# The last 24 units of an attention phase: alternating heads, one ring of seven banks, one block of products

## The chip, the cores and the metric

One program runs on one core of one Trainium2 chip. The metric is the device time of one execution in microseconds, as the median of three runs. The profile comes from one execution on the same core, taken by the hardware profiler.

## The reference

Two blocks follow one another, each with a layer norm, an attention or state-space part and a mixture of experts. The change lies in the first attention, over 4096 tokens of 256 channels with 16 heads of 16 channels:

```python
xd = (x @ W_down).reshape(b, t, h, s)
keys = jnp.einsum('bthk,hik->bthi', xd, tokeys) * scale
queries = jnp.einsum('bthk,hik->bthi', xd, toqueries) * scale
values = jnp.einsum('bthk,hik->bthi', xd, tovalues)
dot = jnp.einsum('bqhs,bkhs->bhqk', queries, keys)
attn = jax.nn.softmax(dot, axis=-1)
out = jnp.einsum('bhqk,bkhs->bqhs', attn, values).reshape(b, t, e)
return out @ W_unify + b_unify
```

All 16 heads take all 4096 x 4096 scores, in float32.

## The kernel before

The program is a sequence of phases, each a block with one instruction stream per engine; the streams are written out by hand and are tied by semaphores. The attention phase (`attention_phase`) works on two heads at a time. A head pair takes 8 rounds, one for each chunk of 512 queries (`NQ`), and a round takes 16 units (`U`), each for 256 keys: 8 pairs, 64 rounds, 1024 units. The loop `halves` runs over 4 values of `i`, each with 16 rounds `r` (`HALF`) of 16 units `u`; `last` marks the last `i`.

A unit has four parts.

- **Score tiles** (`score_tile`, L1161): for each of the two heads and each of two key tiles of 128 keys, TensorE multiplies keys with queries into a bank of 128 x 512 scores. Head 0 lies in rows 0 to 49 of the operands, head 1 in rows 64 to 113: 48 rows hold the channels in split precision, two more subtract each query's maximum. The tiles are counted through the phase by `count`, and tile n lies in bank n modulo 3 (`ST`, `NB` = 3).
- **Exponentials** (`exps`, L1236): ScalarE turns each tile into 128 x 512 probabilities in SBUF. `PR` holds those of four units.
- **Output products** (`pv_part`, L1171): TensorE multiplies the probabilities with values extended by a column of ones, into one bank (`OP`) that gathers a round. The source has 8 products in a unit, one for each head, key tile and half of the queries; the trace shows two matmuls for each, so that a unit has 16.
- **Maxima** (`max_part`, L1155, and VectorE's reductions, L1266 and L1273): a first pass of scores, for the maxima of queries that come 24 units later (`LEAD`). They use the four banks of `SA`.

So in a unit `u` TensorE makes the score tiles of unit u + 1, ScalarE exponentiates them, and TensorE takes the products of unit u - 1. The order on TensorE inside a unit: maximum (head 0), tile (head 1), maximum, tile, then maximum (head 1), tile (head 0), twice. The products are put in by `BLOCKS`: in even units a block of 8 matmuls after the second tile and one after the fourth, in odd units one block of 16 after the third tile. A score tile n waits until the exponential n - 3 has freed its bank (`used`), the products of a unit wait for its exponentials, and the exponentials wait until the products of three units back are done, since they write over their probabilities.

At the end of a round ScalarE copies the gathered outputs to SBUF (`copy_parts`, L1232) after the fourth exponential of the next round's first unit, and SyncE stores them; TensorE's products of that round's first unit wait for the copy. For each next round SyncE loads the rows of negated maxima that VectorE and GpSimd have made (`load_max_rows`, L1044 and L1051); TensorE's first tile of a round waits for them (`mrow_loaded`).

The last 24 units of the phase, from unit 8 of the last but one round, have no maxima to make (`has_max` is false): TensorE's stream there has only tiles and products in the same order, and `SA` lies idle. During them SyncE and GpSimd already prepare the first chunks of the next phase (`outs.load_rows`, `outs.load_recips`, `outs.normalise`, L1345). That phase begins when every engine has ended this one.

Of the kernel before, what the change touches and what calls it, by code (L numbers as in the profile page):

```python
# [14 lines left out]
P = 128  # L15
# [4 lines left out]
CH = 512  # L20
# [945 lines left out]
def attention_phase(nc, q_scratch, k_scratch, v_scratch, max_scratch, den_scratch, recip_scratch, att_scratch, DISP, lead, outs,  # L966
# [10 lines left out]
    with Phase(nc, "attention") as ph:  # L977
# [40 lines left out]
        def count(i, r, u, t):  # L1018
            return FIRST + i * TILES + r * ROUND + 4 * u + t

        def halves(body):
            for i in range(NP // 2):
                body(i, i == NP // 2 - 1)
# [125 lines left out]
        def _(pe):  # L1149
# [8 lines left out]

            def score_tile(h, b, c, kt, used, bank_n):
                pe.wait_ge(st_free, used)  # L1160
                nc.tensor.matmul(ST[bank_n][:, :], KOP[b][64 * h:64 * h + ROWS + 2, kt * P:(kt + 1) * P],  # L1161
                                 QOP[b][64 * h:64 * h + ROWS + 2, c * CH:(c + 1) * CH], start=True, stop=True)\
                    .then_inc(st_ready, 1)

            def pv_part(b, u, exps, key_tiles):
# [8 lines left out]
                if j == 1:  # L1174
                    mm.then_inc(pv_done, 1)

            def unit(i, r, u, last):
# [14 lines left out]
                for half in range(2):  # L1192
                    for j in range(2):
                        if has_max:
                            max_part(half, j, sb_, sc, s_unit, g * U + u + LEAD)
                        if has_tiles:
                            t = 2 * half + j
                            n = count(i, r, u, t)

                            used = n + 1 if (r, u, t) != (0, 0, 0) else n + NB  # L1200
                            score_tile(1 - half, tb, tc, 2 * t_unit + j, used, bank(r, u, t))
                        if (half, j) in BLOCKS[u % 2] and (g or u):
# [12 lines left out]
            for t in range(FIRST):  # L1215
                score_tile(1 - t // 2, 0, 0, t % 2, t + 1, t % NB)

            def body(i, last):
                for r in range(HALF):
                    for u in range(U):  # L1220
                        unit(i, r, u, last)

# [4 lines left out]
        def _(act):  # L1227
# [5 lines left out]

            def exps(tile, n, bank_n):
                act.wait_ge(st_ready, n + 1)
                nc.scalar.activation(PR[:, tile, :], ST[bank_n][:, :], ACT.Exp).then_inc(st_free, 1)  # L1236

            def body(i, last):
                for r in range(HALF):
                    g = i * HALF + r  # L1240
                    for u in range(U):
                        for t in range(4):
                            if not (last and r == HALF - 1 and u == U - 1):
                                if t == 0:
                                    if g or u > 2:
                                        act.wait_ge(pv_done, g * U + u - 2)
                                exps((u + 1) % 4 * 4 + t, count(i, r, u, t), bank(r, u, t))
                            if u == 0 and t == 3 and g:
# [3 lines left out]
            for t in range(FIRST):  # L1252
                exps(t, t, t % NB)
            halves(body)
# [1249 lines left out]
```

## Time and profile before

| | |
|---|---|
| median of three runs | 3711.96 us (3710.63 to 3713.05) |
| profiled execution: span from its first to its last instruction | 3708.1 us, the only time the page gives of it |
| TensorE (PE) busy | 3608.8 us, 97% |
| VectorE (DVE) busy | 3199.3 us, 86% |
| ScalarE (ACT) busy | 2643.1 us, 71% |
| exponentials, 4096 | 2142.4 us busy, 597 ns each |
| mean granted clock of TensorE | 0.988 |

Busy time is the union of an engine's instructions. The instructions of ScalarE and the matmuls of TensorE overlap their neighbours in the trace, so that the mean duration of one is longer than the distance from one to the next. PEld is TensorE's loading of weights, SP is SyncE; a `q` after an engine's name is its instruction queue. In a timeline, neighbours of one kind are merged into one row with a count; idle time stands behind it, with what ended it.

### The profile page before, as it was taken

How to read it: one execution, taken by the hardware profiler on the slowest of the kernel's cores; microseconds unless marked ns; L12 is line 12 of the kernel's file. 1: busy time of each engine (PE TensorE's matmuls, PEld its weight loads, DVE VectorE, ACT ScalarE, POOL GpSimd, SP SyncE). 2: the span in 40 equal slices, each digit the busy share in tenths (PEclk: the TensorE clock that was granted, in tenths of full speed). 3: DMA queues.
4: the chain of work that ended last, by engine and by line, in shares of the span. 5: the costliest groups of instructions: out<-in, count | busy, mean ns of one | idle time of the engine just before them, and what ended most of it. 6: DMA issues, size and time to landing. Idle time of an engine off the chain costs nothing. (4 is left out here: it accounts for less than half of the span.)

```text
span 3708.1 us, 77955 instructions
## 1 busy us (share of the span) xinstructions
PE 3608.8 (97%) x31342; PEld 2065.1 (56%) x31342; DVE 3199.3 (86%) x4508; ACT 2643.1 (71%) x4950; POOL 367.6 (10%) x329
## 2 busy tenths in 40 slices
PE   7899999999999999999999999999998989999998
PEld 6587544444444444444444444444445668888887
DVE  6656899999999999999999999999975757766664
ACT  2455699888888898888989888989896442223332
POOL 0133100000000000000000000000002203403323
PEclk9899999999999999999999999999999999999999
DMA  4920322022022022112112202211012000122332
GB/s 133 256 41 18 113 21 29 4 30 26 7 23 33 6 21 24 19 9 30 24 7 26 27 6 24 33 7 7 4 31 84 34 2 27 56 97 63 82 85 39
DMA packets 297388, 149.13 MB, mean 40 GB/s; under 512 B 216097, under 2 KB 275559, under 8 KB 294480
## 3 DMA queue, kind: packets, MB, share of 16 engines
q1 hardware_dynamic: 284752, 133.61, 19.5%
q0 software_dynamic: 12288, 10.70, 1.7%
q8 instruction: 240, 3.93, 0.4%
q14 instruction: 108, 0.88, 0.1%
HBM read 86.44 MB, written 63.83 MB: 41 GB/s over the span
## 5 line engine op out<-in xcount | busy, mean ns | idle before, releaser
L1236 ACT ACTIVATE probs<-attention_scores_t_sums 128x512 f32<-128x512 f32 x4096 | 2142.4, 597 | 244.5 <-PE attention_scores_t_sums L1161 241.4
L1161 PE MATMUL attention_scores_t_sums<-q_operand,k_operand 50*128 50x512 f32 x2048 | 703.1, 443 | 7.9 <-ACTq L1251 6.1
L1155 PE MATMUL attention_scores_q_sums<-attention_k_operand,attention_q_operand 48*128 48x512 f32 x2048 | 701.2, 439 | 0.3
L1161 PE MATMUL attention_scores_t_sums<-attention_q_operand,attention_k_operand 50*128 50x512 f32 x2048 | 700.2, 443 | 0.0
L1155 PE MATMUL attention_scores_q_sums<-k_operand,q_operand 48*128 48x512 f32 x1952 | 669.9, 440 | 0.2
L1273 DVE TENSOR_REDUCE max_parts<-attention_scores_q_sums 128x1 f32<-128x512 f32 x1008 | 640.0, 672 | 1.1 <-PE attention_scores_q_sums L1155 1.1
L1273 DVE TENSOR_REDUCE attention_max_parts<-attention_scores_q_sums 128x1 f32<-128x512 f32 x992 | 630.0, 672 | 0.0
L1266 DVE TENSOR_REDUCE max_parts<-attention_scores_q_sums 128x2 f32<-128x1024 f32 x504 | 606.8, 1204 | 5.1 <-PE attention_scores_q_sums L1155 5.0
L1171 PE MATMUL attention_o_psum_sums<-probs,v_heads 128*32 128x256 f32 x8192 | 602.1, 388 | 0.0
L1171 PE MATMUL attention_o_psum_sums<-probs,attention_v_heads 128*32 128x256 f32 x8192 | 600.6, 388 | 0.0
L1266 DVE TENSOR_REDUCE attention_max_parts<-attention_scores_q_sums 128x2 f32<-128x1024 f32 x496 | 598.1, 1206 | 0.9 <-PE attention_scores_q_sums L1155 0.6
L1155 PEld LDWEIGHTS attention_scores_q_sums<-attention_k_operand,attention_q_operand 48*128 48x128 f32 x2048 | 320.0, 184 | 390.7 <-issue 119.3
L1155 PEld LDWEIGHTS attention_scores_q_sums<-k_operand,q_operand 48*128 48x128 f32 x1952 | 306.6, 185 | 370.4 <-issue 114.4
L1161 PEld LDWEIGHTS attention_scores_t_sums<-attention_q_operand,attention_k_operand 50*128 50x128 f32 x2048 | 335.1, 184 | 19.6 <-ACT probs L1236 17.5
L1161 PEld LDWEIGHTS attention_scores_t_sums<-q_operand,k_operand 50*128 50x128 f32 x2048 | 337.3, 184 | 10.9 <-ACTq L1251 6.3
L1171 PEld LDWEIGHTS attention_o_psum_sums<-probs,v_heads 128*32 128x32 f32 x8192 | 187.5, 108 | 276.4 <-issue 148.5
L1171 PEld LDWEIGHTS attention_o_psum_sums<-probs,attention_v_heads 128*32 128x32 f32 x8192 | 187.7, 108 | 274.3 <-issue 142.5
L1130 POOL TENSOR_TENSOR attention_neg_max_split<-attention_neg_max,attention_zero 128x8 fp32r<-128x8 f32 x63 | 12.7, 201 | 2310.3 <-DVE attention_neg_max L1280 2310.3
L2007 ACT ACTIVATE mlp_silu<-mlp_gate_sums,mlp_b_gate 128x512 f32<-128x512 f32 x64 | 44.2, 690 | 197.0 <-PE mlp_gate_sums L119 192.8
L119 PE MATMUL experts_out_sums<-experts_w_low,experts_hidden_high 128*128 128x256 f32 x512 | 144.9, 283 | 0.0
L119 PE MATMUL experts_out_sums<-experts_w_high,experts_hidden_high 128*128 128x256 f32 x512 | 143.7, 281 | 0.0
L119 PE MATMUL experts_out_sums<-experts_w_high,experts_hidden_low 128*128 128x256 f32 x512 | 143.7, 281 | 0.0
(331 smaller groups left out, 4674.8 us busy)
## 6 DMA issues: line engine op xcount, KB each, us to landing
expert_rows<-attention_empty_rows SPq DMA_DIRECT2D x16, 516.0 KB, 6.1
v_scratch<-value_chunk SPq DMA_DIRECT2D x16, 512.0 KB, 5.4
w_whole<-in_L_ffn_ew SPq DMA_DIRECT2D x8, 1024.0 KB, 6.7
experts_w_whole<-in_L_ffn_ew SPq DMA_DIRECT2D x8, 1024.0 KB, 5.5
q_operand<-q_scratch SPq DMA_DIRECT2D x24, 256.0 KB, 4.8
k_operand<-k_scratch SPq DMA_DIRECT2D x24, 256.0 KB, 6.4
attention_q_operand<-q_scratch SPq DMA_DIRECT2D x24, 256.0 KB, 4.8
attention_k_operand<-k_scratch SPq DMA_DIRECT2D x24, 256.0 KB, 6.6
```

The source lines that it names most:

```text
L119: mm = nc.tensor.matmul(out, lhs[l], rhs[r], start=first and n == 0, stop=last and n == 2)
L1130: nc.gpsimd.tensor_tensor(MS[par][:, :, 0, :], NEG[:, :, :], ZERO[:, :, :], ALU.add).then_inc(msplit, 1)
L1155: nc.tensor.matmul(SA[:, (2 * h + j) * CH:(2 * h + j + 1) * CH], QOP[b][64 * h:64 * h + ROWS, qt * P:(qt + 1) * P], KOP[b][64 * h:64 * h + ...
L1161: nc.tensor.matmul(ST[bank_n][:, :], KOP[b][64 * h:64 * h + ROWS + 2, kt * P:(kt + 1) * P], QOP[b][64 * h:64 * h + ROWS + 2, c * CH:(c + 1 ...
L1171: mm = nc.tensor.matmul(OP[64 * h + 32 * side:64 * h + 32 * side + 32, :], VH[b][:, 2 * u + j, h, :], PR[:, u % 4 * 4 + 2 * (1 - h) + j, s ...
L1236: nc.scalar.activation(PR[:, tile, :], ST[bank_n][:, :], ACT.Exp).then_inc(st_free, 1)
L1266: nc.vector.tensor_reduce(MPART[par][:, 0, u // 4, first:first + 2], SA[:, 0:2 * CH].rearrange("p (j k) -> p j k", j=2), AX.X, ALU.max).th ...
L1273: nc.vector.tensor_reduce(MPART[par][:, 1, u // 4, first + j:first + j + 1], SA[:, (2 + j) * CH:(3 + j) * CH], AX.X, ALU.max).then_inc(sa_ ...
L2007: nc.scalar.activation(G[m % 2], GP[m % 2][:, :], ACT.Silu, bias=BG[:, m:m + 1])\
```

## The change

The 24 units without maxima get a function of their own on TensorE, `unit_after_maxima`; all other units run as before.

- The four score tiles of a unit come first, alternating between the heads: head 1, head 0, head 1, head 0; the first two take the unit's first key tile, the others its second.
- They go round seven banks: the four of `SA`, then the three of `ST`. A tile waits for the exponential seven tiles back; the first four go into `SA` without such a wait, and before them TensorE waits once until every reduction of maxima is done (`sa_free`).
- The 16 products of a unit then follow in one block.
- ScalarE takes the tiles in the new order from the new banks and writes each to the place in `PR` where the products look for it.

```diff
@@ -1018,6 +1018,18 @@
         def count(i, r, u, t):
             return FIRST + i * TILES + r * ROUND + 4 * u + t
 
+        END_R, END_U = HALF - 1 - LEAD // U, U - LEAD % U
+        END_TILE = count(NP // 2 - 1, END_R, END_U, 0)
+        END_BANKS = NB + 4
+
+        def after_maxima(last, r, u):
+            return last and (r, u) >= (END_R, END_U)
+
+        def end_tile(n):
+
+            k = (n - END_TILE) % END_BANKS
+            return SA[:, k * CH:(k + 1) * CH] if k < 4 else ST[(END_TILE + k - 4) % NB][:, :]
+
         def halves(body):
             for i in range(NP // 2):
                 body(i, i == NP // 2 - 1)
@@ -1156,9 +1168,9 @@
                                  KOP[b][64 * h:64 * h + ROWS, key:key + CH], start=True, stop=True)\
                     .then_inc(sa_ready, 1)
 
-            def score_tile(h, b, c, kt, used, bank_n):
+            def score_tile(h, b, c, kt, used, out):
                 pe.wait_ge(st_free, used)
-                nc.tensor.matmul(ST[bank_n][:, :], KOP[b][64 * h:64 * h + ROWS + 2, kt * P:(kt + 1) * P],
+                nc.tensor.matmul(out, KOP[b][64 * h:64 * h + ROWS + 2, kt * P:(kt + 1) * P],
                                  QOP[b][64 * h:64 * h + ROWS + 2, c * CH:(c + 1) * CH], start=True, stop=True)\
                     .then_inc(st_ready, 1)
 
@@ -1173,6 +1185,21 @@
                                               start=(u == 0 and j == 0), stop=(u == U - 1 and j == 1))
                 if j == 1:
                     mm.then_inc(pv_done, 1)
+
+            def unit_after_maxima(i, r, u):
+                t_round, t_unit = r + (u + 1) // U, (u + 1) % U
+                if t_round < HALF and t_unit == 0:
+                    pe.wait_ge(mrow_loaded[t_round % 2], i * (64 * NQ) + 64 * (t_round // 2 + 1))
+                if (r, u) == (END_R, END_U):
+                    pe.wait_ge(sa_free, 4 * NP * NQ * U + 4)
+                if t_round < HALF:
+                    for e in range(4):
+                        n = count(i, r, u, e)
+                        used = NB if n < END_TILE + 4 else NB + n - END_BANKS + 1
+                        score_tile(1 - e % 2, t_round // NQ % 2, t_round % NQ, 2 * t_unit + e // 2, used, end_tile(n))
+                if u == 1:
+                    pe.wait_ge(o_copied, i * HALF + r)
+                pv_part((r - (u == 0)) // NQ % 2, (u - 1) % U, count(i, r, u - 2, 3) + 1, (0, 1))
 
             def unit(i, r, u, last):
                 g = i * HALF + r
@@ -1198,7 +1225,7 @@
                             n = count(i, r, u, t)
 
                             used = n + 1 if (r, u, t) != (0, 0, 0) else n + NB
-                            score_tile(1 - half, tb, tc, 2 * t_unit + j, used, bank(r, u, t))
+                            score_tile(1 - half, tb, tc, 2 * t_unit + j, used, ST[bank(r, u, t)][:, :])
                         if (half, j) in BLOCKS[u % 2] and (g or u):
                             if u == 1 and g:
                                 pe.wait_ge(o_copied, g)
@@ -1213,12 +1240,15 @@
             pe.sem_inc(mrow_loaded[0], 64)
             pe.sem_inc(sa_ready, 4 * LEAD)
             for t in range(FIRST):
-                score_tile(1 - t // 2, 0, 0, t % 2, t + 1, t % NB)
+                score_tile(1 - t // 2, 0, 0, t % 2, t + 1, ST[t % NB][:, :])
 
             def body(i, last):
                 for r in range(HALF):
                     for u in range(U):
-                        unit(i, r, u, last)
+                        if after_maxima(last, r, u):
+                            unit_after_maxima(i, r, u)
+                        else:
+                            unit(i, r, u, last)
 
             halves(body)
             pv_part(1, U - 1, count(NP // 2 - 1, HALF - 1, U - 2, 3) + 1, (0, 1))
@@ -1231,9 +1261,9 @@
                 act.wait_ge(pv_done, units)
                 nc.scalar.copy(O4[par][:, :], OP[:, :]).then_inc(o_copied, 1)
 
-            def exps(tile, n, bank_n):
+            def exps(tile, n, scores):
                 act.wait_ge(st_ready, n + 1)
-                nc.scalar.activation(PR[:, tile, :], ST[bank_n][:, :], ACT.Exp).then_inc(st_free, 1)
+                nc.scalar.activation(PR[:, tile, :], scores, ACT.Exp).then_inc(st_free, 1)
 
             def body(i, last):
                 for r in range(HALF):
@@ -1244,13 +1274,17 @@
                                 if t == 0:
                                     if g or u > 2:
                                         act.wait_ge(pv_done, g * U + u - 2)
-                                exps((u + 1) % 4 * 4 + t, count(i, r, u, t), bank(r, u, t))
+                                n = count(i, r, u, t)
+                                if after_maxima(last, r, u):
+                                    exps((u + 1) % 4 * 4 + t % 2 * 2 + t // 2, n, end_tile(n))
+                                else:
+                                    exps((u + 1) % 4 * 4 + t, n, ST[bank(r, u, t)][:, :])
                             if u == 0 and t == 3 and g:
                                 copy_parts(r % 2, (g - 1) // 2, g * U)
 
             act.sem_inc(st_free, NB)
             for t in range(FIRST):
-                exps(t, t, t % NB)
+                exps(t, t, ST[t % NB][:, :])
             halves(body)
             copy_parts(0, NP * NQ // 2 - 1, NP * NQ * U)
 
```

## Rows read from the trace of the kernel before

**Rows 1.** the page's head: span of the profiled execution.
```profile
span 3708.1 us, 77955 instructions
```

**Rows 2.** busy us (instructions) of PE, PEld, DVE, ACT, POOL; clock; DMA share; GB/s.
```profile
2655.00:2709.00 54.00, 54.00 (x560) 24.05 (x562) 54.00 (x72) 48.61 (x95) 0.40 (x2) 1.00 0.07 5
2754.80:2809.60 54.80, 54.80 (x498) 23.58 (x494) 1.70 (x4) 48.53 (x95) 9.85 (x6) 1.00 0.19 43
```

**Rows 3.** waits from 2755 to 2809: total us, times, longest.
```profile
PEld attention_scores_t_sums L1161 <- ACT probs L1236: 17.5, 55, 0.4
ACT probs L1236 <- PE attention_scores_t_sums L1161: 4.9, 22, 0.3
```

**Rows 4.** timeline: start, us, engine, line, count, idle before; a period, and the last.
```profile
2755.41 2.56 ACT L1236 ACTIVATE probs<-attention_scores_t_sums 128x512 f32<-128x512 f32 x5 [0.27 <-PE attention_scores_t_sums L1161]
...
2758.14 1.58 ACT L1236 ACTIVATE probs<-attention_scores_t_sums 128x512 f32<-128x512 f32 x3 [0.17 <-PE attention_scores_t_sums L1161]
2758.44 1.07 PE L1171 MATMUL attention_o_psum_sums<-probs,attention_v_heads 128*32 128x256 f32 x16
2759.44 0.81 PE L1161 MATMUL attention_scores_t_sums<-attention_q_operand,attention_k_operand 50*128 50x512 f32 x3
2760.19 0.64 PE L1171 MATMUL attention_o_psum_sums<-probs,attention_v_heads 128*32 128x256 f32 x8
...
2805.72 2.56 ACT L1236 ACTIVATE probs<-attention_scores_t_sums 128x512 f32<-128x512 f32 x5 [0.27 <-PE attention_scores_t_sums L1161]
```

**Rows 5.** timeline of ACT inside the run of five that begins at 2755.41.
```profile
2755.41 0.60 ACT L1236 ACTIVATE probs<-attention_scores_t_sums 128x512 f32<-128x512 f32 x1 [0.27 <-PE attention_scores_t_sums L1161]
...
2756.86 1.11 ACT L1236 ACTIVATE probs<-attention_scores_t_sums 128x512 f32<-128x512 f32 x2
```

**Rows 6.** the page's group of all exponentials: busy us, mean ns, idle before.
```profile
L1236 ACT ACTIVATE probs<-attention_scores_t_sums 128x512 f32<-128x512 f32 x4096 | 2142.4, 597 | 244.5 <-PE attention_scores_t_sums L1161 241.4
```

**Rows 7.** timeline: VectorE's last maxima, and pairs on TensorE.
```profile
2752.68 1.27 DVE L1273 TENSOR_REDUCE max_parts<-attention_scores_q_sums 128x1 f32<-128x512 f32 x2
2752.94 0.50 PE L1155 MATMUL attention_scores_q_sums<-attention_k_operand,attention_q_operand 48*128 48x512 f32 x1
2752.94 0.49 PE L1161 MATMUL attention_scores_t_sums<-attention_q_operand,attention_k_operand 50*128 50x512 f32 x1
2753.28 0.40 PE L1161 MATMUL attention_scores_t_sums<-attention_q_operand,attention_k_operand 50*128 50x512 f32 x1
...
2753.40 0.18 PEld L1155 LDWEIGHTS attention_scores_q_sums<-attention_k_operand,attention_q_operand 48*128 48x128 f32 x1 [0.17 <-DVE max_parts L1273]
...
2754.84 0.97 PE L1161 MATMUL attention_scores_t_sums<-attention_q_operand,attention_k_operand 50*128 50x512 f32 x3
2755.01 1.27 DVE L1273 TENSOR_REDUCE max_parts<-attention_scores_q_sums 128x1 f32<-128x512 f32 x2
```

**Rows 8.** timeline of ACT around the copy of the outputs.
```profile
2776.11 0.42 ACT L1232 COPY o_sides<-attention_o_psum_sums 128x256 f32<-128x256 f32 x1
2776.43 0.60 ACT L1236 ACTIVATE probs<-attention_scores_t_sums 128x512 f32<-128x512 f32 x1
```

**Rows 9.** SyncE's issue of maxima rows; DMA share, 40 slices, 2757 to 2772.
```profile
2758.56 5.89 SPq L1051 DMA_DIRECT2D attention_q_operand<-max_scratch  x4
...
DMA  0020000013224299011300902211502010000000
```

**Rows 10.** timeline of the exit: POOL, PE, ACT.
```profile
2792.18 2.37 POOL L1345 TENSOR_TENSOR attention_t<-attention_t,recip_rows 128x1024 f32<-128x1024 f32 x1 [0.16 <-DMA recip_rows<-recip_scratch]
...
2807.28 2.37 PE L1171 MATMUL attention_o_psum_sums<-probs,attention_v_heads 128*32 128x256 f32 x40
...
2807.64 0.63 ACT L1236 ACTIVATE probs<-attention_scores_t_sums 128x512 f32<-128x512 f32 x1
```

**Rows 11.** as rows 2, around a fall of the granted clock.
```profile
2829.80:2833.40 3.60, 1.39 (x8) 1.06 (x6) 3.34 (x6) 2.25 (x5) 3.29 (x2) 1.00 1.06 411
2833.40:2836.90 3.50, 3.50 (x10) 2.74 (x9) 3.47 (x9) 1.54 (x4) 1.45 (x1) 0.51 0.54 82
```

## The prediction

> **What bounds the kernel now.** I read the page's span first, then the busy time of each engine in two stretches, then the waits and the timeline of the last one. The span is 3708.1 us [rows 1]. The page gives no other time of that execution; the median of the runs, 3711.96 us, is 3.9 us more, and I carry every difference over to the median unchanged.
>
> The change touches 24 units of 1024. They begin where VectorE's maxima end: VectorE is busy for 54.0 of 54.0 us in a stretch before, and for 1.7 us of the 54.8 us from 2754.8 to 2809.6 [rows 2]. In that last stretch no engine is truly full. ScalarE is busy for 48.5 of 54.8 us. TensorE reads as busy throughout, but its matmuls overlap; the waits say how it stands: its weight loads for score tiles stood 55 times, 17.5 us in all, until an exponential was done, and ScalarE stood 22 times, 4.9 us in all, until a score tile was done [rows 3]. Each waits for the other, because three banks hold only three tiles between them. The bound is this round trip.
>
> The period shows it. Runs of 5 and 3 exponentials alternate with gaps of 0.27 and 0.17 us; the run that begins at 2755.41 comes again at 2805.72, 11 periods of two units later, so two units take 4.574 us, one takes 2.287 [rows 4].
>
> **What ScalarE could do.** Inside a run of five, the first exponential ends at 2755.41 + 0.60 = 2756.01 and the fifth at 2756.86 + 1.11 = 2757.97 [rows 5]. Four more in 1.96 us: 0.49 us each. The gap in the busy time understates what is lost, since the first after a stop cannot overlap its forerunner. Four exponentials back to back are 1.96 us, 0.33 us less than a unit takes now. No run here is longer than about five, so I bound the step in a long one: from below by the start-to-start distance inside the run, (2756.86 - 2755.41)/3 = 0.483; from above by busy time over count for all exponentials, 2142.4/4096 = 0.523 [rows 6], where the starts of runs are counted in. I take 0.49, the distance between ends, because ends cannot drift from the true rate.
>
> Here the Trainium skill speaks against the change. Its page "ScalarE: Activation LUTs", section "What ACT_TABLE_LOAD costs", gives an ACTIVATE with immediate operands 186 ns plus 0.833 ns an element, and says that neighbours overlap by about 93 ns: an estimate of 0.52 us for 512 elements. With that step the change would gain 2.7 us less than by the rows' 0.49. The run of five contradicts it so far, but five is short; the case has a place among the rivals, priced by rows.
>
> **The change, part by part.**
>
> *Seven banks.* A tile waits for the exponential seven tiles back instead of three. From TensorE's wake after an exponential to the next exponential of the new tile there lies under 1.3 us (the exponential 0.60, then some 0.6 from matmul to ScalarE, 2754.84 to 2755.41 [rows 7]); three steps cover 1.47 us but leave nothing for the products that stand between, seven cover 3.4 us. So ScalarE is fed as long as TensorE's work of a unit is under 1.96 us.
>
> *TensorE's unit.* A block of 16 products holds TensorE 1.00 us before the next score tile (2758.44 to 2759.44); three tiles in a row take 0.75 us before the next product (2759.44 to 2760.19) [rows 4]. Now two heads alternate. What a pair costs shows where a maximum's matmul and a score tile of the other head start together: both at 2752.94, the next tile 0.34 us later [rows 7], so two tiles take one tile's place. Four tiles are two such steps: 0.53 us (three tiles less one step of 0.22) to 0.67 us (two of 0.34). The unit takes TensorE 1.5 to 1.7 us, below ScalarE's 1.96: ScalarE is the bound. Were pairs not to overlap, four tiles are 0.97 to 1.14 us, the unit 1.97 to 2.14.
>
> *The added wait at the entrance.* Before its first tile the new unit waits until VectorE has reduced every maximum, for four of the seven banks are the maxima's. Now the two tiles after 2754.84 go out at once; they will wait for the end of the two reductions, 2755.01 + 1.27 = 2756.28 [rows 7]. TensorE wakes 0.05 us after such an end (2752.68 + 0.67 = 2753.35, weight load at 2753.40 [rows 7]); I take 0.1 with the second wait that stands there. Queued behind it: four tiles and 16 products. The next exponential then starts at 2756.38 + 0.57 = 2756.95 and ends at 2757.55. Before, it ended at 2756.50. This costs 1.05 us once.
>
> *The copy of the outputs, once in the stretch.* It stands between two exponentials and holds the next one back by 0.32 us (2776.11 to 2776.43 [rows 8]). Now ScalarE has gaps that hide it; later it has none: 0.3 us more. TensorE's products of the following unit wait for it, some 1.4 us, while ScalarE has four tiles ready (1.96 us) and TensorE needs 1.0 for the products and 0.6 to the first new exponential: some 0.3 us is left over, so I cost it at nothing; without that cover each tenth is paid.
>
> *The last round's maxima rows.* SyncE issues them from 2758.56 to 2764.45, and transfers of that stretch end by slice 33 of 40, at about 2769.4 [rows 9]. TensorE will ask for them 28 tiles into the stretch. The 28th exponential starts near 2756.95 + 27 x 0.49 = 2770.2, and the first tile of that round is needed at 2770.7; from 2769.4 it needs 0.6 us. 0.7 us is left: nothing, but not by much.
>
> *The exit.* The last products follow the last exponential. Now 40 of them run in one piece of 2.37 us from 2807.28 to 2809.65, 1.38 us after the last exponential's end (2807.64 + 0.63 = 2808.27) [rows 10]; then only 16 are left, 1.07 us [rows 4] plus 0.05. Gain 0.25. GpSimd has been done since 2792.18 + 2.37 = 2794.55 [rows 10], so nothing else is late there.
>
> **The sum.** The stretch holds 93 exponentials, the first at 2755.41 either way. Before: the last ends at 2808.27. After: the second ends at 2757.55, 91 more at 0.49 make 44.6, the copy 0.3: 2802.45. That is 5.8 us earlier, with the exit 6.1. What follows is released by the last products and moves with them. 3711.96 - 6.1 = **3705.9 us**. With 0.483 the gain is 6.7, with 0.523 it is 3.1.
>
> **The rivals.**
>
> 1. *ScalarE does not hold 0.49 in a long run* but 0.523 [rows 6]: gain 3.1, 3708.9. For it: no long run in the trace. Against it: equal end distances inside the runs of five.
> 2. *TensorE becomes the bound*: the alternating tiles do not overlap, since both are score tiles with two waits between them. At the upper end, 23 units at 2.14 instead of 1.96 cost 4.1 us: gain 2.0, 3710.0. Against it: the pairs of rows 7.
> 3. *Slower: TensorE's granted clock falls to its lower level*, 1.2 GHz. In the stretch it is 1.00; it fell to 0.51 from 2833.4 after 3.6 us in which TensorE was busy for 1.39 [rows 11]. The change puts a pause of under 1 us at the entrance and one of 1.4 us at the copy, and overlapped pairs leave more idle time in each unit. At half the clock a unit of 1.66 takes 3.3 us, 1.35 more than forecast. The gain is gone after 5 such units; all 23 give 3711.96 - 6.1 + 31 = 3737. Against it: no pause is as long as the one before 2833, and TensorE still works over 75% of each unit.
> 4. *The gain does not arrive*: the next phase waits for transfers that do not move, or the granted clock's few falls behind the stretch land worse: gain about 1, 3711. Against it: its first chunks are ready at 2794.55 [rows 10].
> 5. *More is gained*: with 0.483 and an earlier wake at the entrance, 6.8, and 1 us from falls of the clock that land better: 3704.2.
>
> **How the numbers follow.** Forecast 0.60 (own range 3704.6 to 3707.2), rivals 1: 0.12, 2: 0.08, 3: 0.05, 4: 0.05, 5: 0.10. The range 3703.8 to 3709.2 holds the forecast, 1 and 5, 0.82 together; 2 to 4 lie outside. Within 0.2%, or 7.4 us, a measurement of this kernel can hardly tell a change from none (the three runs differ by 2.4 us), and the forecast lies just inside. Faster by more than that: a sixth of the forecast's share and over half of rival 5, with an allowance for terms that I took too carefully, 0.22. Slower by more: rival 3, 0.05. The same: 0.73.
>
> **What would show it.** ScalarE's exponentials in one unbroken run from about 2757 to the copy, and from there to the end, at 0.49; one gap of 0.9 to 1 us before it, released by a score tile; TensorE's tiles starting in pairs, its waits now for exponentials alone; the last products ending at about 2803.6. Wrong: gaps in ScalarE at every unit (2), a step over 0.5 (1), a clock under 1.00 in the stretch (3), a stretch 6 us shorter and a span that is not (4).

## The result and the profile after

The kernel after takes 3705.87 us (median of 21 runs, 3699.85 to 3710.44), the kernel before beside it 3710.96 us (21 runs, 3704.74 to 3715.0). The ratio is 0.9986, 95% interval 0.998 to 0.9993: 5.1 us are gained, by the interval 2.6 to 7.4. The forecast was 3705.9 us, 6.1 us less than the 3711.96 from which it started.

The span is 3700.0 us where it was 3708.1 [rows 1]. Not all of this is the change. I compare one stretch of time in both traces, called the stretch from here on: from the start of the exponential of the last tile made before the 24 units (2755.41 in [rows 4]) to the start of the phase's last copy of outputs. The page's head after:

```profile
span 3700.0 us, 77956 instructions
```

The two ends of the stretch, in the timeline of after:

```profile
2753.70 0.60 ACT L1266 ACTIVATE probs<-attention_scores_t_sums 128x512 f32<-128x512 f32 x1 [0.26 <-PE attention_scores_t_sums L1173]
...
2799.19 1.48 ACT L1266 ACTIVATE probs<-attention_scores_q_sums 128x512 f32<-128x512 f32 x1
2800.72 1.07 PE L1183 MATMUL attention_o_psum_sums<-probs,attention_v_heads 128*32 128x256 f32 x16 [0.89 <-ACT probs L1266]
2801.92 0.37 ACT L1262 COPY o_sides<-attention_o_psum_sums 128x256 f32<-128x256 f32 x1 [1.25 <-PE attention_o_psum_sums L1183]
```

and this is its end before, not shown so far:

```profile
2809.77 0.37 ACT L1232 COPY o_sides<-attention_o_psum_sums 128x256 f32<-128x256 f32 x1 [1.50 <-PE attention_o_psum_sums L1171]
```

After: 2801.92 - 2753.70 = 48.22 us. Before: 2809.77 - 2755.41 = 54.36. The stretch gives 6.14 of the 8.1 us. Another 1.7 lie ahead of it, in code that the change does not touch (2753.70 against 2755.41), and 0.2 behind. In the profiles of this study that start of the stretch lies anywhere from 2752.8 to 2757.9: what lies ahead varies by nearly as much as the change is worth. What lies behind it, from the last copy to the end of the span, takes 896.8 to 904.0 us in them. So the stretch is the instrument below, and single times say little.

The busy times of two parts of the stretch, on either side of the copy in its middle, answer to [rows 2] (columns as there):

```profile
2755.00:2772.00 17.00, 17.00 (x184) 7.57 (x180) 0.00 (x0) 16.79 (x36) 0.29 (x2) 1.00 0.16 7
2773.00:2800.00 27.00, 26.56 (x292) 11.93 (x292) 0.00 (x0) 27.00 (x57) 9.48 (x4) 1.00 0.27 82
```

ScalarE is busy for 27.00 of 27.00 us in the second, and in the first it lacks 0.21 us at the left edge alone: it no longer stops. That alone does not make it the bound, since TensorE reads as busy for 17.00 of 17.00 us; the even ends below and the run with half an exponential show that it is. The granted clock is 1.00. The waits from 2755.5 to 2801 have no row of ScalarE but that edge, where [rows 3] had 22:

```profile
PEld attention_scores_q_sums L1173 <- ACT probs L1266: 6.7, 20, 0.4
PEld attention_scores_t_sums L1173 <- ACT probs L1266: 5.5, 16, 0.4
...
PEld attention_o_psum_sums L1183 <- ACT o_sides L1262: 1.6, 1, 1.6
...
ACT probs L1266 <- PE attention_scores_q_sums L1173: 0.9, 1, 0.9
```

The entrance, in the timeline (start, us, engine, line, count, idle before):

```profile
2754.61 0.73 PE L1173 MATMUL attention_scores_q_sums<-attention_q_operand,attention_k_operand 50*128 50x512 f32 x4 [0.99 <-DVE max_parts L1307]
...
2755.21 2.06 ACT L1266 ACTIVATE probs<-attention_scores_q_sums 128x512 f32<-128x512 f32 x4 [0.92 <-PE attention_scores_q_sums L1173]
2755.27 1.07 PE L1183 MATMUL attention_o_psum_sums<-probs,attention_v_heads 128*32 128x256 f32 x16
2756.27 0.29 PEld L1173 LDWEIGHTS attention_scores_t_sums<-attention_q_operand,attention_k_operand 50*128 50x128 f32 x3 [0.41 <-ACT probs L1266]
...
2757.94 0.73 PE L1173 MATMUL attention_scores_q_sums<-attention_q_operand,attention_k_operand 50*128 50x512 f32 x3
```

Four score tiles take 0.73 us together, and the products follow 0.66 us after their start: they start in pairs. The next units' tiles begin at 2756.27 and 2757.94, so one unit of TensorE alone is 1.67 us. The weight loads there read as waiting 0.41 us for an exponential; but the tile at 2757.94 needs the second of the four exponentials from 2755.21, which ended near 2756.30. Where the releaser named had long been done, the gap is something else: here it stands at every step from products back to tiles, and the products' matmuls run until the tiles begin. In most units from the fifth on there is a true wait as well: the load of a unit's fourth tile stands about 0.24 us and begins 0.05 us after the exponential that frees its bank.

ScalarE's rate must be read from ends. The four exponentials from 2755.21 end at 2757.27, the last of the stretch at 2799.19 + 1.48 = 2800.67. Between lie 88 more and a copy of 0.28 (below): (2800.67 - 2757.27 - 0.28) / 88 = 0.490 us each. The recorded duration of one exponential meanwhile grows from 0.60 to 1.48 us, because the starts run ahead of the ends.

The copy in the middle (ScalarE and TensorE, same columns):

```profile
2771.91 1.04 ACT L1266 ACTIVATE probs<-attention_scores_q_sums 128x512 f32<-128x512 f32 x1
2772.39 0.83 ACT L1262 COPY o_sides<-attention_o_psum_sums 128x256 f32<-128x256 f32 x1
2772.64 2.06 ACT L1266 ACTIVATE probs<-attention_scores_q_sums 128x512 f32<-128x512 f32 x3
2773.27 0.59 PEld L1183 LDWEIGHTS attention_o_psum_sums<-probs,attention_v_heads 128*32 128x32 f32 x16 [1.55 <-ACT o_sides L1262]
...
2774.08 2.09 ACT L1266 ACTIVATE probs<-attention_scores_t_sums 128x512 f32<-128x512 f32 x3
```

The copy ends 2773.22 - 2772.95 = 0.27 us after the exponential ahead of it. The next exponential ends 0.77 us after that one (three end by 2774.70, so the first of them at 2773.72), where 0.49 would pass without a copy: the copy costs 0.28. TensorE stands 1.55 us for it and still costs nothing: the exponentials' ends go on every 0.49, 2774.70 for the three from 2772.64, 2776.17 for the three from 2774.08.

### The profile page after: what moved, and what is told of

Its sections match the earlier page's. It is cut to its first block and busy times, and to the rows that moved or that the text cites. A ratio compares the mean times of both kernels' runs of the same rounds, so it can differ in the third digit from the quotient of the medians.

```text
span 3700.0 us, 77956 instructions
## 1 busy us (share of the span) xinstructions
PE 3600.1 (97%) x31342; PEld 2061.4 (56%) x31342; DVE 3200.6 (87%) x4508; ACT 2641.3 (71%) x4950; POOL 365.2 (10%) x329
## 5 line engine op out<-in xcount | busy, mean ns | idle before, releaser
L1173 PE MATMUL attention_scores_t_sums<-attention_q_operand,attention_k_operand 50*128 50x512 f32 x1995 | 681.9, 442 | 0.0
L1307 DVE TENSOR_REDUCE max_parts<-attention_scores_q_sums 128x1 f32<-128x512 f32 x1008 | 653.9, 700 | 1.1 <-PE attention_scores_q_sums L1167 1.1
L1307 DVE TENSOR_REDUCE attention_max_parts<-attention_scores_q_sums 128x1 f32<-128x512 f32 x992 | 643.1, 699 | 0.0
L1300 DVE TENSOR_REDUCE max_parts<-attention_scores_q_sums 128x2 f32<-128x1024 f32 x504 | 620.7, 1231 | 5.6 <-PE attention_scores_q_sums L1167 5.5
L1300 DVE TENSOR_REDUCE attention_max_parts<-attention_scores_q_sums 128x2 f32<-128x1024 f32 x496 | 611.1, 1232 | 0.8 <-PE attention_scores_q_sums L1167 0.6
L1173 PEld LDWEIGHTS attention_scores_t_sums<-attention_q_operand,attention_k_operand 50*128 50x128 f32 x1995 | 326.3, 184 | 5.7 <-ACT probs L1266 5.5
```

The costliest lines, as they stand in the source:

```text
L1173: nc.tensor.matmul(out, KOP[b][64 * h:64 * h + ROWS + 2, kt * P:(kt + 1) * P], QOP[b][64 * h:64 * h + ROWS + 2, c * CH:(c + 1) * CH], star ...
L1300: nc.vector.tensor_reduce(MPART[par][:, 0, u // 4, first:first + 2], SA[:, 0:2 * CH].rearrange("p (j k) -> p j k", j=2), AX.X, ALU.max).th ...
L1307: nc.vector.tensor_reduce(MPART[par][:, 1, u // 4, first + j:first + j + 1], SA[:, (2 + j) * CH:(3 + j) * CH], AX.X, ALU.max).then_inc(sa_ ...
```

## The experiments

The theory: the gain is ScalarE unbound, by seven banks that cover the round trip and by a unit of TensorE that is shorter than 1.96 us. Rivals: the order of the work alone does it; the banks alone do it; the clock decides. Where no number of runs is given, a time is that of one run. The kernel before took 3707.33 us beside the kernels with three banks, with heads in turn (first run), with old places and with half an exponential; 3708.6 beside the repeated kernels; 3712.36 beside the others.

**The ring cut back to three banks**, new order kept:

```diff
-            return SA[:, k * CH:(k + 1) * CH] if k < 4 else ST[(END_TILE + k - 4) % NB][:, :]
+            return ST[n % NB][:, :]
...
-                if (r, u) == (END_R, END_U):
-                    pe.wait_ge(sa_free, 4 * NP * NQ * U + 4)
...
-                        used = NB if n < END_TILE + 4 else NB + n - END_BANKS + 1
+                        used = n + 1
```

> The changed kernel with the old ring of three banks; the alternating heads and the one block of products stay. The stretch is counted from the start of the exponential of the last tile made before the 24 units to the start of the last copy of outputs: 54.36 us before, 48.22 after. Theory (the ring is what lets ScalarE run back to back): the fourth tile of a unit waits for the exponential of the unit's first, 1.2 us from tile to tile, then 0.33 to the products, 1.00 of products: 2.55 us a unit, stretch 58 to 62, longer than before. Rival (order and block bring the gain, the banks little): stretch 48 to 52.

Measured: 3746.22 us, stretch 92.58, far beyond either number: what was expected of this run did not reckon with the clock. The timeline of a unit:

```profile
2759.24 0.73 PE L1173 MATMUL attention_scores_t_sums<-attention_q_operand,attention_k_operand 50*128 50x512 f32 x3
2759.83 2.07 ACT L1264 ACTIVATE probs<-attention_scores_t_sums 128x512 f32<-128x512 f32 x4 [0.60 <-PE attention_scores_t_sums L1173]
2760.48 0.18 PEld L1173 LDWEIGHTS attention_scores_t_sums<-attention_q_operand,attention_k_operand 50*128 50x128 f32 x1 [0.94 <-ACT probs L1264]
2760.48 0.50 PE L1173 MATMUL attention_scores_t_sums<-attention_q_operand,attention_k_operand 50*128 50x512 f32 x1 [0.51 <-ACT probs L1264]
...
2761.91 0.73 PE L1173 MATMUL attention_scores_t_sums<-attention_q_operand,attention_k_operand 50*128 50x512 f32 x3
```

Busy times and clock in stretches (columns as in [rows 2]):

```profile
2755.00:2763.50 8.50, 6.96 (x62) 2.87 (x61) 0.12 (x1) 6.69 (x15) 0.40 (x2) 1.00 0.21 2
2763.50:2800.00 36.50, 33.65 (x180) 12.12 (x179) 0.00 (x0) 18.68 (x38) 5.92 (x3) 0.50 0.20 58
2800.00:2845.00 45.00, 41.76 (x229) 15.45 (x233) 0.00 (x0) 22.24 (x43) 3.46 (x2) 0.50 0.01 4
```

The fourth tile finds no bank and stands until the first exponential is done; a unit takes 2.67 us (2759.24 to 2761.91) at full clock, more than the 2.287 of before. So the new order without the banks loses. On top, after TensorE had stood in every such unit (its matmuls 0.51 us, its weight loads 0.94), its granted clock went from 1.00 (2.4 GHz) to 0.50 (1.2 GHz) and stayed there for 82 us; units then took 4.1 us. Was that fall the pauses' doing?

**The pauses filled**: the same kernel with three matmuls of no use into `SA` ahead of each fourth tile.

```diff
+                        if e == 3 and (r, u) != (END_R, END_U):
...
+                            for k in range(3):
+                                nc.tensor.matmul(SA[:, k * CH:(k + 1) * CH], KOP[1][64:64 + ROWS, 0:P], QOP[1][64:64 + ROWS, 0:CH],
+                                                 start=True, stop=True)
```

> The kernel with three banks, alternating heads and one block (stretch 92.6, granted clock 0.50 from the fourth unit on, 4.1 us a unit), with three more matmuls of TensorE in each unit, into the idle banks of the maxima, at the place where it waits for the unit's first exponential; nothing reads them. Theory (the clock fell because TensorE stood still for 0.9 us in each unit of 2.67): the clock stays at 1.00 and the unit at 2.67, stretch 62 to 65, faster with more work. Rival (the clock falls for another reason, or the fill lies in the way): stretch 90 or more.

Measured: 3720.63 us, stretch 63.32. Busy times in stretches:

```profile
2755.00:2763.50 8.50, 8.12 (x76) 4.16 (x68) 1.96 (x4) 7.03 (x15) 0.40 (x2) 1.00 0.19 2
2763.50:2815.00 51.50, 51.50 (x448) 27.90 (x441) 0.00 (x0) 39.86 (x78) 9.45 (x4) 1.00 0.15 45
```

The clock is 1.00 throughout, and the stretch is 29 us shorter with more work in it. The unit is still 2.67: that is the price of three banks, and 24 units at 0.38 more than before's 2.287 account for the 9 us that the stretch is longer than before's. With the pauses there was a fall and without them none. That points to TensorE standing still as its cause, but it is one run of each, and in other kernels below a fall came in one run and not in the next.

**Heads in turn**: seven banks and the block of 16, but tiles in the order head 1, 1, 0, 0; run twice.

```diff
-                        score_tile(1 - e % 2, t_round // NQ % 2, t_round % NQ, 2 * t_unit + e // 2, used, end_tile(n))
+                        score_tile(1 - e // 2, t_round // NQ % 2, t_round % NQ, 2 * t_unit + e % 2, used, end_tile(n))
...
-                                    exps((u + 1) % 4 * 4 + t % 2 * 2 + t // 2, n, end_tile(n))
+                                    exps((u + 1) % 4 * 4 + t, n, end_tile(n))
```

> The changed kernel with two tiles of head 1 and then two of head 0; seven banks and one block stay. Theory (four tiles that cannot overlap make TensorE's unit 1.97 to 2.14 us, at or over ScalarE's 1.96): stretch 49 to 52.5, TensorE without waits for exponentials, gaps on ScalarE. Rival (TensorE has room to spare, the pairs are idle ornament): stretch 48.2, as after.

> The kernel with heads in turn once more. Theory (TensorE starts the second head's tile beside the first head's by itself, the order is worth nothing, and the 1.0 us at the copy was a chance fall of the clock): stretch 48.2 to 48.4 at a clock of 1.00. Rival (heads in turn leave TensorE less cover at the copy, clock or not): 49.0 to 49.4 again, the gaps behind the copy.

Measured: 3709.37 us, stretch 49.25; and 3704.72, stretch 48.22, as the changed kernel's to the hundredth. The first had one fall of the clock behind the copy, and its exponentials were late only there (columns as in [rows 2]):

```profile
2770.90:2774.30 3.40, 2.16 (x25) 1.00 (x28) 0.00 (x0) 3.40 (x10) 0.00 (x0) 1.00 0.00 0
2774.30:2777.70 3.40, 3.40 (x28) 1.30 (x32) 0.00 (x0) 2.62 (x6) 0.00 (x0) 0.50 0.09 25
```

So 49.25 lies in the range that I had for tiles that cannot overlap, but for another reason, and the second run bears out the rival. With seven banks and one block, alternation is worth nothing. Why, the timeline of the first run shows:

```profile
2760.54 0.50 PE L1173 MATMUL attention_scores_t_sums<-attention_q_operand,attention_k_operand 50*128 50x512 f32 x1
2760.55 0.50 PE L1173 MATMUL attention_scores_q_sums<-attention_q_operand,attention_k_operand 50*128 50x512 f32 x1
2760.88 0.39 PE L1173 MATMUL attention_scores_t_sums<-attention_q_operand,attention_k_operand 50*128 50x512 f32 x1
2760.89 0.39 PE L1173 MATMUL attention_scores_q_sums<-attention_q_operand,attention_k_operand 50*128 50x512 f32 x1
...
2762.21 0.49 PE L1173 MATMUL attention_scores_q_sums<-attention_q_operand,attention_k_operand 50*128 50x512 f32 x1
```

The ring goes four banks of `scores_q`, three of `scores_t`, so this unit's order in the program is t, t, q, q; they start t, q, t, q. TensorE pairs the heads itself, across program order, when the four stand together; units are 1.67 us apart as before (2760.54, 2762.21).

**Old places of the products**: seven banks and alternating heads, but products in the places that `BLOCKS` gives them.

```diff
-                if t_round < HALF:
-                    for e in range(4):
+                for e in range(4):
+                    if t_round < HALF:
...
-                pv_part((r - (u == 0)) // NQ % 2, (u - 1) % U, count(i, r, u - 2, 3) + 1, (0, 1))
+                    if divmod(e, 2) in BLOCKS[u % 2]:
...
+                        pv_part((r - (u == 0)) // NQ % 2, (u - 1) % U, count(i, r, u - 2, 3) + 1, BLOCKS[u % 2][divmod(e, 2)])
```

> The changed kernel with the products in their old places (two blocks of 8 in even units, 16 after the third tile in odd ones); seven banks and alternating heads stay. Theory (a further block costs TensorE some 0.13 us and the unit stays at 1.75 to 1.95, under 1.96): stretch 48.2 to 48.8, ScalarE still unbroken. Rival (the one block carries part of the gain): stretch 50 or more with gaps on ScalarE.

Measured: 3708.3 us, stretch 48.60. Exponentials end every 0.49 but for the pause at the entrance and the copy, and are late twice at the start (0.53 and 0.62) and once behind the copy (0.70). With seven banks and alternating heads, the one block is worth 0.4 us.

**Seven banks alone**: the two edits of the last two kernels together; run twice.

```diff
-                        score_tile(1 - e % 2, t_round // NQ % 2, t_round % NQ, 2 * t_unit + e // 2, used, end_tile(n))
+                        score_tile(1 - e // 2, t_round // NQ % 2, t_round % NQ, 2 * t_unit + e % 2, used, end_tile(n))
...
+                    if divmod(e, 2) in BLOCKS[u % 2]:
```

> The seven banks alone: heads in turn and the products in their old places, as before the change. Theory (two tiles of one head between two blocks of products cannot overlap, and each further block costs TensorE time, so TensorE becomes the bound at 2.2 to 2.45 us a unit): stretch 52 to 57, about as before. Rival (the banks are the whole of the gain): stretch 48.2 to 49.

> The seven banks alone once more. Theory (chance fall of the clock at the entrance; at full clock the unit is 2.06 us by the rows of the first look from 2779 on): without a fall a stretch of 50 to 51, between before and after. Rival (with this order the clock falls at the entrance every time): 58 to 61 again.

Measured: 3717.82 us, stretch 59.88; and 3713.4, stretch 55.42. Busy times in stretches of the first:

```profile
2755.00:2758.40 3.40, 2.42 (x18) 0.93 (x14) 1.77 (x4) 2.13 (x5) 0.40 (x2) 1.00 0.03 5
2758.40:2778.90 20.50, 20.50 (x119) 6.97 (x118) 0.00 (x0) 11.98 (x23) 0.00 (x0) 0.50 0.13 5
2779.00:2815.00 36.00, 35.78 (x362) 14.38 (x362) 0.00 (x0) 34.66 (x69) 9.45 (x4) 1.00 0.18 62
```

Both times the clock fell right behind the pause at the entrance, for 20.5 and 10.2 us. Where it was 1.00, eight exponentials ended in 4.12 us, 2.06 a unit, and ScalarE was late for a tile twice in each eight. TensorE's unit is longer there than ScalarE's 1.96, because its tiles come in smaller groups, of two and three between products. The group of two, at full clock:

```profile
2783.27 0.49 PE L1173 MATMUL attention_scores_t_sums<-attention_q_operand,attention_k_operand 50*128 50x512 f32 x1
...
2783.60 0.39 PE L1173 MATMUL attention_scores_q_sums<-attention_q_operand,attention_k_operand 50*128 50x512 f32 x1
2783.93 0.64 PE L1183 MATMUL attention_o_psum_sums<-probs,attention_v_heads 128*32 128x256 f32 x8
```

Two tiles of one head hold up the products for 0.66 us, as long as the four in one block of the changed kernel (2754.61 to 2755.27).

I had 2.2 to 2.45 a unit for it, the rival a stretch like the changed kernel's; both failed, and the second run's 55.42 lies between the numbers of its two theories. At full clock the banks alone thus shorten the unit from 2.287 to 2.06 us, over two thirds of the way to 1.96; but both runs lost more than that to the clock. For the whole gain the banks need one of the two edits of order with them, and either will do.

**Half an exponential**: ScalarE takes 256 of each tile's 512 columns in the stretch; half of the probabilities there are left out.

```diff
-            def exps(tile, n, scores):
+            def exps(tile, n, scores, w=CH):
...
+                nc.scalar.activation(PR[:, tile, 0:w], scores[:, 0:w], ACT.Exp).then_inc(st_free, 1)
...
+                                    exps((u + 1) % 4 * 4 + t % 2 * 2 + t // 2, n, end_tile(n), CH // 2)
```

> The changed kernel whose exponentials in the stretch take 256 of 512 columns; the other half of the probabilities is left as it was, so the output is not the reference's. Theory (ScalarE alone is the bound, TensorE's own unit is 1.66 us): the stretch falls until TensorE bounds it, 23 units at 1.66 to 1.75: 41 to 43. Rival (the unit is bound by a round trip through the seven banks or by TensorE): the stretch stays above 46.

Measured: 3701.02 us, stretch 42.09. Timeline:

```profile
2787.59 0.73 PE L1173 MATMUL attention_scores_q_sums<-attention_q_operand,attention_k_operand 50*128 50x512 f32 x3
2788.18 0.39 ACT L1266 ACTIVATE probs<-attention_scores_t_sums 128x256 f32<-128x256 f32 x1 [0.45 <-PE attention_scores_q_sums L1173]
...
2789.25 0.73 PE L1173 MATMUL attention_scores_t_sums<-attention_q_operand,attention_k_operand 50*128 50x512 f32 x3
2789.84 0.39 ACT L1266 ACTIVATE probs<-attention_scores_q_sums 128x256 f32<-128x256 f32 x1 [0.45 <-PE attention_scores_t_sums L1173]
```

With ScalarE relieved, it waits for a score tile in every unit, and the unit is TensorE's, 1.66 us on both engines. In the changed kernel TensorE has 0.3 us a unit left; the bound there is ScalarE.

**The entrance opened**: the ring begins with the two banks of `SA` that VectorE frees first, then the three of `ST`, so that the full wait stands ahead of the sixth tile, not the first.

```diff
-            return SA[:, k * CH:(k + 1) * CH] if k < 4 else ST[(END_TILE + k - 4) % NB][:, :]
+            return ST[(END_TILE + k - 2) % NB][:, :] if 2 <= k < 5 else SA[:, k % 5 * CH + k // 5 * 2 * CH:(k % 5 + 1) * CH + k // 5 * 2 * CH]
...
-                if (r, u) == (END_R, END_U):
-                    pe.wait_ge(sa_free, 4 * NP * NQ * U + 4)
...
+                        if n in (END_TILE, END_TILE + 5):
+                            pe.wait_ge(sa_free, 4 * NP * NQ * U + (2 if n == END_TILE else 4))
```

> The changed kernel with another order in the ring: first the two banks of the maxima that VectorE frees first, then the three old ones, then the last two; TensorE waits for the last maxima only before the sixth tile. Theory (the pause of 1.0 us at the entrance is the wait for all maxima, and ScalarE is the bound behind it): the second exponential follows the first at 0.49, stretch 47.2 to 47.4, 1.0 us less than after; time about 6 us under before, hardly told from after. Rival (what is gained at the entrance is lost later, at the maxima rows or the copy): stretch 48.0 to 48.3.

**And exponentials over pairs**: this entrance, a ring of three pairs of banks, one exponential over 1024 columns.

```diff
+            def exp_pair(tile, n):
+                act.wait_ge(st_ready, n + 2)
+                nc.scalar.activation(PR[:, tile:tile + 3:2, :], end_pair(n).rearrange("p (j k) -> p j k", j=2), ACT.Exp)\
+                    .then_inc(st_free, 2)
```

> As the open entrance, and one exponential takes the two tiles of a pair (1024 columns over two neighbouring banks); the ring has three such pairs. Theory (ScalarE is the bound, and a part of its 0.49 us is paid per instruction: the copy of 256 columns took 0.265, the exponential of 512 took 0.49, so 1024 columns take 0.92 to 0.94 instead of 0.98): stretch 44.3 to 45.5, time 9 to 10 us under before. Rival (a ring of three coarse pieces makes TensorE and ScalarE wait for each other again): stretch 47 or more, gaps of ScalarE at every unit.

Measured, 11 runs each beside 21 of the kernel before (3712.36 us): 3704.99 and 3704.16, ratio 0.9979 (0.997 to 0.9988) for either; stretches 47.20 and 45.29. Both stretches are as expected; the second time is 8.2 us under before, where 9 to 10 were. The timeline of the first, around its first tiles:

```profile
2756.44 1.29 DVE L1307 TENSOR_REDUCE max_parts<-attention_scores_q_sums 128x1 f32<-128x512 f32 x2
2756.63 0.46 PE L1173 MATMUL attention_scores_q_sums<-attention_q_operand,attention_k_operand 50*128 50x512 f32 x2
2756.86 0.60 ACT L1266 ACTIVATE probs<-attention_scores_t_sums 128x512 f32<-128x512 f32 x1 [0.27 <-PE attention_scores_t_sums L1173]
...
2757.36 1.08 ACT L1266 ACTIVATE probs<-attention_scores_q_sums 128x512 f32<-128x512 f32 x2
```

The second exponential starts 0.50 us after the first, not 1.51: the 1.02 us of the entrance were a matter of the order of the banks alone. The pairs of the second kernel, in the timeline:

```profile
2755.49 1.94 ACT L1275 ACTIVATE probs<-attention_scores_q_sums 128x1024 f32<-128x1024 f32 x2 [0.30 <-PE attention_scores_q_sums L1177]
...
2757.31 1.03 ACT L1275 ACTIVATE probs<-attention_scores_t_sums 128x1024 f32<-128x1024 f32 x1
2758.22 1.96 ACT L1275 ACTIVATE probs<-attention_scores_q_sums 128x1024 f32<-128x1024 f32 x2
```

and a row of its waits from 2754 to 2798:

```profile
PEld attention_scores_q_sums L1177 <- DMA attention_q_operand<-max_scratch: 1.5, 1, 1.5
```

Ends at 2757.43, 2758.34, 2760.18: 0.917 us a pair against 0.98 for two. It would gain more but for the last round's maxima rows, for which TensorE now waits 1.5 us: ScalarE's ends are 1.52 apart there, 0.6 more than elsewhere. Times tell neither from the other; their stretches are 1.0 and 2.9 us shorter than the changed kernel's.

**The changed kernel again**, beside the two repeated kernels above:

> The changed kernel once more, for a second look at its clock. Theory (a fall of the granted clock after the pauses at the entrance and the copy is chance, and the kernel is as open to it as e2 and e7): a stretch of 48.2 without a fall; with one, 1 us (at the copy) to 10 us more. Rival (the changed kernel's order is proof against it): 48.2 in any case; one look can refute this, not prove it.

> As e9, a third look at the changed kernel's clock: 48.2 without a fall, 49 to 58 with one.

Measured: 3710.64 and 3710.48 us against 3708.6 for one run of the kernel before on that chip; stretches 48.21 and 48.22, clock 1.00 in them. No fall came, which leaves open whether the changed kernel is proof against one. By these two times one would call the change a loss of 2 us. The stretch, the same to 0.01 us in three profiles, says what the 21 runs say.

## Why the prediction was right

The terms below came out one by one, most of them to 0.1 us, and that is what was right. That 3705.9 meets 3705.87 so closely is luck: the three runs from which I started lie 1.0 us above the median of 21, the medians differ by 5.1 us and not by 6.1, and the two offset each other.

- **The bound.** Right: it was the round trip, and with seven banks ScalarE is the bound. Three banks in the new order are slower than before even at full clock (2.67 against 2.287 a unit), and seven in the old order faster (2.06).
- **The step.** 0.49 expected, 0.490 measured over 88 exponentials with no other stop than the copy. Rival 1's 0.523 is out. The estimate of 0.52 from the figures of the Trainium skill's page "ScalarE: Activation LUTs", "What ACT_TABLE_LOAD costs", does not hold for these exponentials; the measurement decides. The prediction's choice of ends over busy time per count was what mattered.
- **TensorE's unit.** 1.5 to 1.7 expected, 1.66 to 1.67 measured. Its reason was half right: tiles of the two heads do start together, but the alternation that I credited is not needed. Two of its figures were misread: the three tiles of 0.75 us in the trace before already hold a pair (starts 2759.44, 2759.45 and 2759.79), so 0.53 for four was too short. And since two tiles of one head take 0.66 us, four without overlap would be nearer 1.3 than the 0.97 to 1.14 of rival 2 (an estimate from these rows). Rival 2 is out for this kernel; a unit of TensorE over 1.96 is met in the kernel with the banks alone, at 2.06.
- **The entrance.** 1.05 expected, 1.51 - 0.49 = 1.02 measured, released by VectorE as said.
- **The copy.** 0.3 expected, 0.28 measured; TensorE's wait of 1.55 us (1.4 expected) cost nothing.
- **The maxima rows.** Expected to cost nothing, with 0.7 us to spare; they cost nothing. The weight load that is put down to them stands 0.41 us here, no more than at every unit, and the tiles begin 1.96 us after the last unit's as elsewhere. In the two further profiles of the changed kernel it stands 0.89 and 0.93 us, so TensorE did wait some half a microsecond; the stretch stayed 48.21 and 48.22, because ScalarE had tiles ready. The paired exponentials show how near the rows were.
- **The exit.** From the last exponential's end to the copy 1.25 us, before 1.50: 0.25, as expected.
- **The sum.** From the first exponential's start to the last one's end 46.97 us (2753.70 to 2800.67), 47.04 expected; with the exit 6.14 of 6.1. The last products ended near 2801.8 rather than 2803.6 because the stretch began 1.7 us earlier.
- **The clock.** Rival 3's mechanism is real: it cost 29 us in the ring of three, and some 9 and 5 in the two runs of the banks alone (an estimate, against 24 units at 2.06). The changed kernel escapes it in all three profiles. Why it does is open: ahead of the fall in the banks-alone kernel TensorE was busy for 2.42 of 3.40 us, and over a like 3.40 us at the changed kernel's entrance for 2.41, at its copy for 2.16, with no fall. The chance of 0.05 that I gave it can't be judged from this. The changed kernel (columns as in [rows 2]):

```profile
2753.30:2756.70 3.40, 2.41 (x26) 1.02 (x26) 1.48 (x4) 2.22 (x6) 0.40 (x2) 1.00 0.03 2
2771.00:2774.40 3.40, 2.16 (x26) 1.02 (x24) 0.00 (x0) 3.40 (x9) 0.00 (x0) 1.00 0.04 10
```

- **Rivals 4 and 5.** Behind the stretch the first two profiles differ by 0.2 us (898.3 before, 898.1 after). One pair does not show that the gain arrives: in the two further profiles of the changed kernel that part takes 904.0 and 902.5 us. The runs do show it, 21 of each kernel, with 5.1 us and an interval of 2.6 to 7.4 that holds the stretch's 6.14; rival 4's gain of 1 and the 7.8 of rival 5 lie outside.

One expectation misread the view: "TensorE's waits now for exponentials alone". The rows name exponentials, yet the 0.41 us entries stand where that exponential was long done; the true waits are those of about 0.24 us at the fourth tile.

## What to carry to other kernels

Where two engines wait for each other in turns, count the round trip in steps of the slower one: the ring must hold that many buffers, and the faster engine's block of other work counts in the trip (three buffers were too few here, seven enough). More buffers alone brought part of it (2.06 a unit at full clock); for the rest the order of the work must let the faster engine's unit fit under the slower one's. Read rates between ends of instructions, and judge a change of this size by its own stretch, not by a few times of the whole.

## What the runs showed of the hardware

- ScalarE's recorded starts run ahead in a long run: durations of one and the same exponential grew from 0.60 to 1.48 us while ends kept 0.490 us. Mean duration (1.00 us in this stretch) says nothing of its cost there.
- Score matmuls of the two heads started out of program order (2760.54 to 2760.89 above). The Trainium skill's page "TensorE: Matmul & The Clock Gate", "Step-by-step: what each phase is for", has matmuls stay in program order; for starts in different row groups these rows show otherwise.
- More work made a kernel faster: with three matmuls of no use a unit the clock stayed at 1.00 and the stretch was 29 us shorter (one run of each).
- The same kernel and the same pause brought a fall of the clock from 1.00 to 0.50 in one run and none in another (heads in turn: 49.25 and 48.22).
